# Attention A: value matmuls of neighbouring steps in one visit of TensorE, with four buffers of probabilities

**Profile.** How to read it: one execution, slowest core, us unless ns; L and a number is a source line. 1 busy time by engine, 2 the same in 40 slices (tenths; PEclk the granted TensorE clock), 3 DMA queues, 4 the chain that set the end, 5 groups by cost and what they waited for, 6 DMA issues and landing times. The chain is left out here.

```text
span 699.2 us, 10715 instructions
## 1 busy us (share of the span) xinstructions
PE 612.3 (88%) x3840; PEld 336.4 (48%) x3840; DVE 452.2 (65%) x849; ACT 348.3 (50%) x652; POOL 259.3 (37%) x301
## 2 busy tenths in 40 slices
PE   3554988888898888899999999988998999999997
PEld 1331332332333322267566666644566666666564
DVE  3458788878887876257657484557976774847432
ACT  1320777777777877734343343436644433435231
POOL 1320121321314343144754655530000746554553
PEclk9765899999999999999999999999989999999999
DMA  4589550000220020030302103000002011030400
GB/s 114 145 165 241 105 80 2 3 2 3 92 58 2 2 62 3 2 121 0 122 0 67 56 0 121 1 0 3 1 1 87 36 50 73 0 122 0 152 15 16
DMA packets 29685, 37.15 MB, mean 53 GB/s; under 512 B 4396, under 2 KB 24244, under 8 KB 29620
## 3 DMA queue, kind: packets, MB, share of 16 engines
q1 hardware_dynamic: 29632, 36.46, 19.1%
HBM read 28.78 MB, written 7.47 MB: 52 GB/s over the span
## 5 line engine op out<-in xcount | busy, mean ns | idle before, releaser
L696 POOL TENSOR_TENSOR hidden<-gated,wide_or_masked 128x512 f32<-128x512 f32 x128 | 166.6, 1306 | 171.2 <-DVE gated L1178 65.2
L971 DVE TENSOR_REDUCE tile_max<-ps 128x2 f32<-128x1024 f32 (+1 forms) x144 | 170.6, 1221 | 34.8 <-PE ps L1357 28.6
L781 ACT ACTIVATE probs<-ps 128x512 f32<-128x512 f32 (+1 forms) x320 | 155.3, 560 | 71.1 <-PE ps L1378 70.8
L1178 DVE SCALAR_TENSOR_TENSOR gated<-ps,bl_s,silu 128x512 f32<-128x512 f32 x128 | 95.8, 749 | 125.8 <-ACT silu L872 97.8
L872 ACT ACTIVATE silu<-ps,bl_s 128x512 f32<-128x512 f32 x128 | 88.1, 689 | 163.8 <-PE ps L1498 162.7
L1496 PE MATMUL ps<-xn_t_hi,w_lo 128*128 128x512 f32 x256 | 140.3, 548 | 1.1 <-DVE ctx_tok L995 0.7
L1508 PE MATMUL ps<-hidden,w_s 128*128 128x512 f32 x256 | 130.5, 594 | 0.0
L1378 PE MATMUL ps<-stacked_k_q 54*128 54x512 bf16 (+3 forms) x384 | 84.1, 339 | 24.0 <-ACT probs L781 16.8
L1498 PE MATMUL ps<-xn_t_hi,w_hi 128*128 128x512 f32 x256 | 100.8, 394 | 0.0
L1497 PE MATMUL ps<-xn_t_lo,w_hi 128*128 128x512 f32 x256 | 99.7, 390 | 0.0
L673 POOL TENSOR_SCALAR_AFFINE_SELECT probs<-probs 128x512 f32<-128x512 f32 x64 | 40.0, 637 | 126.5 <-ACT probs L781 126.5
(11 more groups left out here) (125 smaller groups left out, 617.5 us busy)
## 6 DMA issues: line engine op xcount, KB each, us to landing
wide_or_masked<-expert_weights SPq DMA_DIRECT2D x32, 512.0 KB, 5.4
qk_parts<-scratch SPq DMA_DIRECT2D x48, 128.0 KB, 2.7
stacked_k_q<-qk_parts SPq DMA_DIRECT2D x16, 288.0 KB, 9.3
scratch<-in_wl SPq DMA_DIRECT2D x1, 2048.0 KB, 9.8
stacked_k_q<-qk_parts SPq DMA_DIRECT2D x16, 96.0 KB, 2.6
w_s<-in_wl SPq DMA_DIRECT2D x2, 512.0 KB, 4.7
x_rolled<-in_x SPq DMA_DIRECT2D x2, 256.0 KB, 3.3
stacked_k_q<-max_t SPq DMA_DIRECT2D x32, 6.0 KB
```

The lines of the kernel that those rows point to most:

```text
L696: nc.gpsimd.tensor_tensor(hidden[:, k % 3, :], gated[:, k % 2, :], ew_wide[f_index % 2][:, i // 2, :], ALU.mult).then_inc(s_hid, 1)
L781: nc.scalar.activation(probs[:, k % PROBS, h, 0:w], ps[:, ring2_bank(entry), 0:w], ACT.Exp, scale=A_SCALE).then_inc(s_ring2_read, 1)
L971: nc.vector.tensor_reduce(dst, src, AX.X, ALU.max, negate=True).then_inc(s_ring1_read, 1)
L1178: nc.vector.scalar_tensor_tensor(out=gated[:, k % 2, :], in0=ps[:, 2 * (k % 2) + 1, :], scalar=bl1_s[:, n, 2 + half:3 + half], in1=silu_s[ ...
```

**Old kernel.**

| | us |
|---|---|
| time, median of 3 runs (lowest to highest) | 701.88 (701.26 to 701.95) |
| the profiled execution's own time | 700.97 |
| its span in the trace | 699.2 |
| TensorE matmuls busy | 612.3 (88%) |
| VectorE busy | 452.2 (65%) |
| ScalarE busy | 348.3 (50%) |
| GpSimd busy | 259.3 (37%) |
| exponentials (line 781), 320 of them | 155.3 busy, 71.1 idle before |
| tile maxima (line 971), 144 of them | 170.6 busy, 34.8 idle before |
| score matmuls (line 1378), 384 records | 84.1 busy, 24.0 idle before |
| score matmuls for the maxima (line 1343), 384 records | 72.8 busy, 15.9 idle before |
| value matmuls (line 1394), 768 records | 78.7 busy, 5.1 idle before |

**Task.**

```python
q, k, v = heads(x @ W_query), heads(x @ W_key), heads(x @ W_value)
scores = jnp.einsum('bhqd,bhkd->bhqk', q, k)
scores = jnp.where(causal[None, None], -jnp.inf, scores)
scores = scores + alibi_bias(H, t, scores.dtype)[None]
scores = scores / jnp.sqrt(jnp.asarray(DH, scores.dtype))
w = jax.nn.softmax(scores, axis=-1)
ctx = jnp.einsum('bhqk,bhkd->bqhd', w, v).reshape(b, t, H * DH)
return ctx @ W_proj + b_proj
```

**Modification.** The list places PV of steps 0 and 1 after S2 of step 2, PV 2 after S2 of step 3, PV 3 and 4 after step 5, PV 5 and 6 after step 7, PV 7 and 8 after step 9, and PV 9, as before, after step 0 of the next unit. There are four buffers of probabilities in place of three. Every wait follows the list by itself.

```diff
--- before.py
+++ after.py
@@ -79,7 +79,9 @@
 
 SLOTS = 2
 BANKS2 = (4, 5, 7)
-PROBS = 3
+PROBS = 4
+
+WEIGH_AFTER = {2: (0, 1), 3: (2,), 5: (3, 4), 7: (5, 6), 9: (7, 8)}
 
 
 def attention_order():
@@ -121,10 +123,9 @@
                     order.append(("TURN", 0, l))
                 if u == GROUPS and (s, l) in ((6, 0), (7, 0)):
                     order.append(("PROJECT", 0, s - 6))
-            if s:
-                order.append(("PV", u, s - 1))
-            elif u:
+            if s == 0 and u:
                 order.append(("PV", u - 1, N_STEPS - 1))
+            order += [("PV", u, t) for t in WEIGH_AFTER.get(s, ())]
     return order + [("PV", UNITS - 1, N_STEPS - 1), ("CTX_COPY", UNITS - 1, 1), ("CTX", UNITS - 1, 1)]
```

**Outcome.** The kernel now needs 4.2% more time.

| | before | after |
|---|---|---|
| time, median (lowest to highest), us | 701.91 (701.26 to 703.28), 4 runs | 731.42 (729.18 to 734.57), 4 runs |
| the profiled execution's own time, us | 700.97 | 729.18 |
| its span, us | 699.2 | 727.3 |
| its mean granted TensorE clock | 0.958 | 0.928 |
| first matmul of the first mixture of experts, us into the span | 298.76 | 325.79 |

The ratio is 1.0421 (95% interval 1.0378 to 1.0464): 29.5 us slower. In the two profiled executions, 28.2 us apart, 27.0 us have arisen by the end of attention A.

A forecast was written before the change was run, and what follows sets the result against it. The prediction held that the hand-over between score matmuls and exponentials through three PSUM banks paces attention, with no engine full. Net +1.1 us a unit over eight units gave +9 us, 711 us, range 702.5 to 718 us (8 in 10).

The forecast's parts named there:

- The fourth buffer adds no PSUM bank: Attention stage: the fourth probabilities buffer adds no bank, so three banks still hold only three exponentials, 1.55 us.
- The change halves the number of visits: Attention stage: no work is removed, but TensorE makes half the visits to value matmuls, with four double visits a unit.
- The sum: Attention units: +1.3 us, about +0.3 us for each of two double visits, and -0.8 us net +1.1 us a unit.
- A joined visit starves ScalarE, since three banks hold only three exponentials, 1.55 us, and adds 0.33 us of idle time: Pair of full attention steps: one ScalarE idle time of 1.63 us replaces two of 0.65, +0.33 us.
- Joined visits behind 256-wide steps cost more: Two double visits a unit follow steps whose exponentials take 1.21 us; banks run dry sooner, about +0.3 us each.
- 0.8 us a unit is given back by the vanished waits for the context copy and by change-overs: Value matmuls' 0.45 us wait for the copy goes; a joined visit may save some 0.1 us: -0.8 us.
- the terms for single pairs: Costs per double visit in attention: +0.33 us for full steps, about +0.3 us more behind 256-wide steps.
- The sum was made at full clock: One attention unit, 27.7 us long, was read at full clock; the forecast has no term for a lower clock.
- The way to the other side: TensorE really paces attention; fewer change-overs and no copy wait save some 6 us, 696 us; chance of faster 0.14.

**Why the direction was right and the size was not.**

The forecast was 711 us, 9 us slower; measured were 731.42, 29.5 us slower (ratio 1.0421, 1.0378 to 1.0464). The main cause is twofold, in about equal parts. Joined visits keep TensorE from the scores so long that ScalarE runs dry; with the clock brought back to that of the kernel before, 15.2 us were left. And TensorE then idles in the steps between, and its clock is at half rate more of the time; bringing the clock back gained 14.2 us. In the stage, ScalarE's waits for scores grew from 51.7 to 79.3 us, and the stage by 27.0 us.

- *The fourth buffer adds no PSUM bank.* Right, and in the old order it changes nothing: with four buffers the kernel took 701.73 us against 701.98. Whether the new order needs it was not run.
- *The change halves the number of visits.* Not quite: a unit has six in place of ten. The sum itself counted four fewer.
- *A joined visit starves ScalarE, since three banks hold only three exponentials, 1.55 us, and adds 0.33 us of idle time.* Right in kind: a joined visit took 1.83 us, and behind one that follows 512-wide score steps (a wide pair) ScalarE idles once for 1.44 us in place of twice 0.65 or 0.70. That is some 0.1 us more, not 0.33: the sum had 1.63 us, and part of the difference is the change-over that joining saves, 0.13 us (1.83 us for a joined visit, 2 x 0.98 for two).
- *Joined visits behind 256-wide steps cost more.* Right in kind, where it could be seen: with only these two pairs joined the fourth unit was 0.82 us longer at full clock (28.50 against 27.68), with only the two wide pairs 0.19 us (27.87). In the fifth unit the wide pairs cost 0.99 us (31.45 against 30.46), which no term of the sum foresaw.
- *0.8 us a unit is given back by the vanished waits for the context copy and by change-overs.* This was too much. The waits of value matmuls for the copy did vanish (4.4 us in the stage, then none), but the waits of score matmuls for exponentials grew from 15.8 to 24.5 us. ScalarE still has the copy to do, and in its step a wait of 0.45 us for the copy gave way to one of 0.59 us for an exponential: the wait moved. Four change-overs at 0.13 us are 0.5 us. With that alone the sum, which had 1.3 + 0.6 = 1.9 us for the joined visits, would have been 1.9 - 0.5 = 1.4 us a unit. The two units at full clock measured 1.50 (29.85 against 28.35) and 1.81 (32.27 against 30.46), at least 12 us in eight units, not 9. That 1.4 comes near is in part luck, since the terms for single pairs were off.
- *The sum was made at full clock.* This is the step that failed: the clock's cost stood at nothing. I read the clock, 1.00 in one unit of the kernel before, and took it to stay. In the changed kernel the mean over the span fell from 0.958 to 0.928, which is 46 us more at 1.2 GHz (2 x 0.072 x 727.3 less 2 x 0.042 x 699.2). Units at clock 1.00, 0.94 and 0.89 were longer than before by 1.50, 2.56 and 3.40 us, so there each us at half clock costs some 0.3 us. In the seventh and the last unit, at 0.85 and 0.74, they were longer by 4.91 and 9.22 us, which comes to nearly 0.5 us for each us at half clock. These two units hold 14.1 of the stage's 27.0 us. A joined visit of 1.9 us took 3.60 us at the lower clock.
- That the clock is a cause, and not a companion, was shown by adding work: with 166 score matmuls repeated in steps where TensorE idles in the changed kernel, the median clock was again that of the kernel before (0.956) and the time fell from 731.42 to 717.18 us. By the Trainium skill, TensorE: Matmul & The Clock Gate, section "A second HAM failure mode: psum-queue depth-cycling", a kernel whose matmuls cycle through PSUM banks, with frequent short idle times between their groups, had its clock swing between its levels. The trace agrees: TensorE was busy 3.77 of 5 us, with no wait over 1.11 us, and the clock was 0.82 in that stretch. Nothing in the prediction weighed this.

*The way to the other side*, that TensorE paces the stage and gains from fewer visits, did not happen: the change-over exists (0.13 us), but the stage grew by 27.0 us, about as much as ScalarE's waits for scores (27.6 us).

Half of the four pairs cost 13.0 us (the wide ones) and the other half 12.3 us (the narrow ones), together 25.3 of the 29.5 us. With one wide pair alone, steps 5 and 6, the kernel took 706.3 us against 701.07, and about 3 of these 5.2 us came at an equal clock: the fourth unit was hardly longer than before (27.73 us against 27.68), but the fifth was 0.86 us longer (31.32 against 30.46). With work added in one step only (step 4, beside both wide pairs) the loss went from 13.0 to 8.9 us, a gain not clear of the noise. In one trace of each, the clock of the sixth unit went from 0.85 to 1.00, but the last unit had 0.81. So filling one step doesn't cure it, and I can't say which idle time brings the fall on: with TensorE busy 3.78 and 3.77 us of 5 and waits of 1.10 and 1.11 us, the changed kernel kept the clock in one unit (235 to 240 us) and lost it in the next (265 to 270 us).

**What to carry to other kernels.**

Where two engines hand work to each other through a few buffers, compare the longest time that one of them is away with what the buffers hold. Here joining visits saved a change-over (0.13 us), but kept TensorE away for 1.83 us, and the banks held 1.55 us of exponentials. Before a sum is made at full clock, ask whether the change makes TensorE's work burstier: filling idle places gave back some 14 us here through the clock alone. A repeat of a matmul in an idle place is a cheap test for it. And look at more than one unit: the fourth and the fifth differed by 0.8 us in what the same order cost.

**What the runs showed of the hardware that I had not expected.**

- TensorE's clock fell in a stage where it was busy 86% of the time (202.41 of 235.70 us) and its longest wait was 1.2 us.
- With two joined visits a unit, four repeated 512-wide score matmuls in step 4 left the length of the fourth unit as it was, 27.87 us, and the kernel lost 8.9 us in place of 13.0 (not clear of the noise).
- Each us at half clock cost 0.3 us in the third and fourth unit and up to 0.5 us in the last two.
- The mean clock differs from run to run: ten runs of one kernel, with one joined visit a unit, spread over 7.7 us (702.65 to 710.33), with clocks from 0.958 to 0.946.
